# Half-row products, scratch rows in threes and a split query in the second attention of a two-layer block

## The chip, the core and the metric

The program runs on one core of a Trainium2 chip. The metric is device time in microseconds (us) of one execution, lower is better. The engines are named as in the profile: PE (TensorE, with PEld for its weight loads), DVE (VectorE), ACT (ScalarE), POOL (GpSimd) and SP (SyncE), whose queue issues nearly all transfers.

## What is computed

Eight batches of 256 tokens by 256 features go through two layers, each an attention and a gated feed-forward network. The first layer's attention has one head; its network quantises its activations to 16 bits over all tokens. The second layer, which the change is about, begins with a layer norm of `x`, sixteen heads of width 16 without a scale or a mask, and an output projection:

```python
Q = proj(q, Wq, bq)
K = proj(k, Wk, bk)
V = proj(v, Wv, bv)
scores = jnp.einsum('bhqd,bhkd->bhqk', Q, K)
attn = jax.nn.softmax(scores, axis=-1)
out = jnp.einsum('bhqk,bhkd->bhqd', attn, V)
out = out.transpose(0, 2, 1, 3).reshape(B, S, D)
return jnp.einsum('bsd,ed->bse', out, Wo) + bo
```

Queries come from the normed output of layer 0, keys and values from the context. What follows (gate, residual, norm, an 8-bit network) needs a maximum over all tokens, so nothing of the last network starts before the last batch of the attention is through.

## The kernel before

The five engines are programmed by hand, each with its own list in a fixed order; semaphores join them. There is no scheduler. The order around the change is set by three small tables: `AHEAD`, `TENSOR_SIDE` and `VECTOR_SIDE`.

**Exact products from halves.** Keys and queries are held as two f16 parts, high (`KH`) and low (`KL`). A product of a query and a key is the sum of high by high, high by low and low by high. So the parts go through DRAM (`k_scratch`, `q_scratch`) and come back stacked on partitions: `QS` holds 96 rows for a pair of heads, and `KS` holds the same rows for each of the two heads with zeros in the other head's rows (`clear_stack`). Rows 96 to 127 of `QS` hold the negative row maxima of all heads as high and low f16 parts (`place_max`), and those of `KS` a constant pattern that picks the right head (`place_sel`), so that the product comes out with its maximum already taken off.

**The down stage.** For each batch `b` PE runs `down(b)`, 36 products of layer 0's last projection in two halves `q`. Behind it stand the turn of the normed query (`turn_query(b - 1)`, four f32 transposes of `QN`) and `project(b - 2)`, four f32 products with `AT`. DVE adds the residual, takes the statistics, norms the query (`query_norm`) and makes the low part (`query_low`), ACT copies the turned query (`place_query`) and makes the high part (`query_high`). From batch 4 on the stage also takes the maxima of attention batch 0, two units at a place (`FIRST_MAXIMA`).

**The attention bodies.** A body is one batch, in sixteen steps `h`, one a head. `scores(b, u, e)` at L1605 makes the 256 by 256 products of one head of pair `u` (two matmuls of 128x256) in PSUM bank 2 or 3, ACT exponentiates them (`exps`, L1258), and `values` (L1617) multiplies them with `V` in four column quarters, four heads at a time, f32. Beside this `smax` (L1570) makes the products of the **next** batch, one unit at a time, in banks 0 and 1, and DVE takes their maxima (`maxima`, L801); `AHEAD` says how many units stand ahead of each step. After the sixteenth unit DVE splits the maxima (`max_parts`), PE turns them (`max_rows`, L1580), and ACT copies them to the 32 rows for eight pairs in two pieces (`place_max`, L1253). The body's `side` work belongs to the batch before: last values, the copy of the heads (`heads`), their turn, the division by the sum, `out` (L1638), and on DVE `add`, `stats`, `norm` and `maximum`. Bodies 1 to 6 run in hardware loops. Bodies are called 0 to 7 here.

Of the kernel before, what the change touches and what calls it, by code (L numbers as in the profile page):

```python
# [41 lines left out]
AHEAD = (2, 1, 2, 2, 1, 1, 1, 1, 1, 1, 1, 1, 1, 0, 0, 0)  # L42
FIRST_MAXIMA = ((0, 0), (0, 0), (0, 0), (0, 0), (0, 2), (2, 2), (2, 2), (2, 4))
ROWS_AT = 13
PLACE_AT = (13, 14)
PLACED_BY = 1
# [11 lines left out]
TENSOR_SIDE = {0: ("values 2",), 2: ("values 3",), 4: ("heads 0",), 5: ("heads 1",), 9: ("values 0",), 11: ("turn",),  # L58
               12: ("values 1",), 14: ("out 0", "out 1")}
SCALAR_SIDE = {2: ("heads",), 11: ("turn",)}  # L60

VECTOR_SIDE = {0: ("add 0",), 2: ("add 1", "stats 0"), 3: ("stats 1",), 5: ("aggregate",), 7: ("variance", "divide"),
               8: ("scale 0",), 9: ("scale 1",), 12: ("norm 0",), 13: ("norm 1",), 15: ("maximum",)}

# [21 lines left out]
def build(nc, x, ctx, mask, g_x, g_f, w0g, w0u, w0d, wq, bq, wk, bk, wv, bv, wo, bo,  # L90
          clip_x, clip_d, w1g, w1u, w1d, out):
    ds = bass.ds
    q_dram = nc.dram_tensor("q_scratch", [2, D, T], F16).ap()
    k_dram = nc.dram_tensor("k_scratch", [2, D, T], F16).ap()
    with ExitStack() as st:
# [22 lines left out]
        sel = sb("sel", [P, HEADS], F16)  # L118
# [86 lines left out]
        KS = gu(3072, 6144, F16).rearrange("p (z u e k) -> p z u e k", z=3, u=PAIRS, e=2)  # L205
        QS = gu(9216, 3072, F16).rearrange("p (z u q) -> p z u q", z=3, u=PAIRS)
        QN = by_slot(H[:, :, :].rearrange("p t d -> p (t d)")[:, 1536:2560], QT)
        QTr = by_slot(H[:, :, :].rearrange("p t d -> p (t d)")[:, 2560:3584], DC)
# [28 lines left out]
        def scr(dram, part):  # L237

            return dram[part].rearrange("(g p) (b t) -> p b g t", p=P, b=B)
# [4 lines left out]
        def _(sp):  # L244
# [35 lines left out]
            for part, buf in enumerate((KH, KL)):  # L280
                for g in range(DC):
                    sp.dma_start(scr(k_dram, part)[:, :, g, :], buf[:, :, g, :]).then_inc(s_("k_out"), 16)
# [11 lines left out]
            def load_keys(b, slot):  # L294


                for row, part in enumerate((0, 0, 1)):
                    for eo in range(2):
                        src = k_dram[part].rearrange("(u e r) t -> e r u t", e=2, r=DK)[eo, :, :, ds(b * S, S)]
                        at = 32 * row + DK * eo  # L300
                        sp.dma_start(KS[at:at + DK, slot, :, eo, :], src).then_inc(s_(f"stack_in{slot}"), 16)

            def load_queries(b, slot):

                for row, part in enumerate((0, 1, 0)):
# [1461 lines left out]
```

## Time and profile before

| | us |
|---|---|
| three runs, median (lowest to highest) | 467.19 (467.17 to 467.29) |
| the profiled execution, its own time | 467.4 |
| its span in the trace | 465.5 |
| down stage with the maxima of batch 0, about 214 to 268 in the trace | 54 |
| attention bodies 0 to 7, about 269 to 398 | 129 |

The trace counts from the first instruction. An instruction's start plus its length is its end; for PE the ends are modelled, so the distance from one start to the next tells more than a length. A row with "xN" merges N instructions. f32 products are recorded as two instructions each, so "x8" of them are four products.

### The profile page before, as it was taken

Reading aid. Unit: us, or ns where it says so; the run is one execution under the profiler, and the core shown is the slowest. Engines: PE = TensorE matmul, PEld = TensorE weight load, DVE = VectorE, ACT = ScalarE, POOL = GpSimd, SP = SyncE. Lnnn points to the kernel's source line nnn. Section 1 sums busy time; section 2 is a strip of 40 time slices with the busy share of each in tenths; the row PEclk is TensorE's granted clock in tenths of the full one; section 3 lists DMA queues with packets and bytes.
Section 4 is the critical chain, followed back from the end, with each engine's and each line's share of the span. In section 5 each row is a group of like instructions: output and inputs, shape, how many; then the busy total and the mean of one; then the engine's idle time right before and its main releaser. Section 6 shows DMA issues by size and latency. Waiting matters only on the chain.

```text
span 465.5 us, 7799 instructions
## 1 busy us (share of the span) xinstructions
PE 408.7 (88%) x2737; PEld 256.5 (55%) x2737; DVE 365.1 (78%) x754; ACT 327.6 (70%) x470; POOL 139.3 (30%) x120
## 2 busy tenths in 40 slices
PE   2999899789999929988899888999999998869974
PEld 2889688545544404456788653545655554533343
DVE  2779957756877997997878876788898883477997
ACT  4747488686658886878577568787777778429970
POOL 3111199530006777540211104300110100005626
PEclk9999999999999968989999989999999999999999
DMA  8930100603100000000044212122022000000005
GB/s 260 347 117 0 46 0 2 180 29 128 33 3 0 0 0 1 0 1 0 1 131 131 58 39 67 34 68 69 7 63 68 1 0 1 1 0 0 2 0 182
DMA packets 35072, 24.09 MB, mean 52 GB/s; under 512 B 3552, under 2 KB 34400, under 8 KB 34912
## 3 DMA queue, kind: packets, MB, share of 16 engines
q1 hardware_dynamic: 34464, 23.67, 16.7%
q8 instruction: 19, 0.31, 0.3%
q14 instruction: 13, 0.11, 0.1%
q10 hardware_dynamic: 576, 0.00, 0.1%
HBM read 17.37 MB, written 6.29 MB: 51 GB/s over the span
## 4 chain that ended last, share of the span: by engine, by line
PE 57%; DVE 25%; ACT 9%; issue 5%; POOL 2%; DMA 1%; DVEq 0%; SPq 0%; ACTq 0%; POOLq 0%
PE PS L1472 15%; PE PS L1617 7%; PE PS L1570 5%; PE PS L1547 5%; PE PS L1605 4%; DVE GU L801 4%; PE PS L1563 3%; PE PS L1335 3%; PE PS L1381 3%; PE PS L1363 2%; PE PS L1638 2%; DVE gmx L955 2%; PE PS L1395 1%; PE PS L1402 1%; DVE GU L948 1%
## 5 line engine op out<-in xcount | busy, mean ns | idle before, releaser
L801 DVE TENSOR_REDUCE GU<-PS 128x2 f32<-128x512 f32 x128 | 82.2, 681 | 18.0 <-PE PS L1570 16.6
L1472 PE MATMUL PS<-KQ,W 128*128 128x512 f16 x396 | 89.6, 386 | 4.4 <-ACT GU L1174 3.8
L1258 ACT ACTIVATE GU<-PS 128x512 f32<-128x512 f32 x128 | 73.5, 598 | 26.5 <-PE PS L1605 24.8
L1472 PEld LDWEIGHTS PS<-KQ,W 128*128 128x128 f16 x396 | 38.8, 99 | 51.0 <-ACT GU L1174 4.1
L371 POOL TENSOR_TENSOR brstd<-bvare,half 128x2 f32<-128x2 f32 x16 | 11.9, 746 | 160.4 <-DVE bvare L872 105.4
L1010 ACT ACTIVATE GU<-PS 128x512 f32<-128x512 f32 (+1 forms) x64 | 40.0, 657 | 22.0 <-PE PS L1472 11.6
L1570 PE MATMUL PS<-GU 96*128 96x512 f16 x128 | 45.8, 384 | 9.4 <-DVE GU L801 5.7
L1605 PE MATMUL PS<-GU 128*128 128x256 f16 x256 | 48.3, 273 | 1.8 <-ACT GU L1258 1.5
L432 POOL TENSOR_TENSOR GU<-GU 128x1024 int32<-128x1024 int32 x12 | 28.1, 2357 | 32.2 <-DVE GU L706 32.2
L1605 PEld LDWEIGHTS PS<-GU 128*128 128x128 f16 x256 | 22.6, 98 | 21.8 <-ACT GU L1258 7.5
L1547 PE MATMUL PS<-W,GU 128*128 128x256 f16 x288 | 33.1, 272 | 1.4 <-issue 1.4
L1617 PE MATMUL PS<-GU 128*32 128x256 f32 x512 | 34.1, 385 | 0.0
L1547 PEld LDWEIGHTS PS<-W,GU 128*128 128x128 f16 x288 | 28.1, 98 | 6.6 <-issue 1.9
L1570 PEld LDWEIGHTS PS<-GU 96*128 96x128 f16 x128 | 11.9, 97 | 28.7 <-DVE GU L801 21.5
L1408 PE MATMUL PS<-ident 128*128 128x512 f16 x107 | 25.2, 383 | 0.0
L1335 PE MATMUL PS<-ident,GU 128*128 128x128 f32 x112 | 17.3, 295 | 8.7 <-ACT GU L1033 8.3
L1715 PE MATMUL PS<-KQ,W 128*128 128x512 f16 x96 | 22.5, 380 | 2.0 <-DVEq L943 1.5
L667 DVE TENSOR_REDUCE gmx<-GU 128x1 f32<-128x512 f32 x24 | 15.6, 680 | 9.4 <-ACT GU L1010 9.3
L468 POOL TENSOR_TENSOR GU<-GU 128x512 f32<-128x512 f32 x12 | 15.3, 1272 | 18.2 <-ACT GU L1304 18.2
L1617 PEld LDWEIGHTS PS<-GU 128*32 128x32 f32 x512 | 13.4, 109 | 12.3 <-issue 5.3
L1335 PEld LDWEIGHTS PS<-ident,GU 128*128 128x128 f32 x112 | 14.1, 152 | 10.2 <-issue 8.0
L1201 ACT ACTIVATE H<-GU,sc 128x1536 int16<-128x1536 int32 x8 | 12.5, 1574 | 10.0 <-DVEq L775 5.0
(211 smaller groups left out, 861.3 us busy)
## 6 DMA issues: line engine op xcount, KB each, us to landing
GU<-k_scratch SPq DMA_DIRECT2D x48, 64.0 KB, 2.4
GU<-q_scratch SPq DMA_DIRECT2D x24, 128.0 KB, 2.6
k_scratch<-KQ SPq DMA_DIRECT2D x4, 512.0 KB, 5.4
q_scratch<-KQ SPq DMA_DIRECT2D x32, 64.0 KB, 1.7
out<-H SPq DMA_DIRECT2D x16, 128.0 KB, 1.8
GU<-in_ctx SPq DMA_DIRECT2D x4, 256.0 KB, 3.5
GU<-in_mask_BxS_ik SPq DMA_DIRECT2D x1, 1024.0 KB, 7.5
ui<-in_ctx SPq DMA_DIRECT2D x4, 256.0 KB, 5.9
```

The source lines that it names most:

```text
L432: pool.tensor_tensor(GUI[:, k, part], GI[k % 2][:, part], SQ[k % 2][:, part], ALU.mult).then_inc(s_("m_pool"), 1)
L801: dve.tensor_reduce(NMX[:, c, 2 * u:2 * u + 2], bank(at + c).rearrange("p (e k) -> p e k", e=2), AX.X, ALU.max, negate=True).then_inc(s_(" ...
L1010: cp = lambda o, i_: act.activation(o, i_, ACT.Copy)
L1258: act.activation(PT[:, u, e].rearrange("p c q -> p (c q)"), bank(2 + e), ACT.Exp).then_inc(s_("pt_ready"), 1)
L1335: last = pe.transpose(dst[:, c * S + q * P:c * S + q * P + P], src[:, q, c * P:c * P + P], ident[:, :])
L1408: mm(bank(at), ident16[:, :], ident16[:, :].unsqueeze(1).broadcast_to([P, 4, P]), start=True, stop=True)
L1472: last = mm(out_, W0[:, n, wz, d * 768 + j * P:d * 768 + j * P + P], XT[xz][:, d, TW * c:TW * c + TW], start=(e == 0 and d == 0), stop=(e ...
L1547: last = mm(bank(b % 2)[:, q * D:q * D + D], OHL[:, k, at:at + P], W0[:, 2, wz, k * D:k * D + D], start=(n == 0), stop=(n == 17))
L1570: mm(bank(at + c), QS[0:96, slot, u, c * P:c * P + P], KS[0:96, slot, u].rearrange("p e k -> p (e k)"), start=True, stop=True).then_inc(s_ ...
L1605: last = mm(bank(2 + e)[:, k * S:k * S + S], KS[:, slot, u, e, k * P:k * P + P], QS[:, slot, u], start=True, stop=True)
L1617: last = mm(bank(4 + g // 2)[32 * r:32 * r + 32, (g % 2) * S:(g % 2) * S + S], VX[:, z, k, 4 * g + r], PT[:, 2 * g + r // 2, r % 2, k], st ...
L1715: last = mm(bank(2 * (k % 3) + w), W1[:, w, d * 768 + k * P:d * 768 + k * P + P], XT[0][:, d, ds(TW * c, TW)], start=(d == 0), stop=(d == ...
```

## The change

It has six parts.

1. **Half-row stacks.** Each head has its own 48 rows of parts and 2 rows of maxima (`STACK`, `TERMS`): even heads start at partition 0, odd heads at 64. `smax` is now one head, two products 48 rows deep and 256 wide, instead of half the queries of two heads in one product 96 rows deep and 512 wide. `scores` is two products 50 rows deep instead of 128. No zeros and no pattern are needed; the whole of `KS` is set to one instead, so that rows 48 and 49 are ones.
2. **Scratch rows in threes.** The scratch tensors hold the three parts of a row beside each other. A stack is loaded with 2 transfers for the keys and 2 for the queries (before 6 and 3); the stores are 6 for the keys and 6 a batch for the queries (before 4 and 4).
3. **Maxima by DMA.** ACT copies the turned maxima once, 32x256, to `MT` (`copy_rows`); two transfers spread them to the rows of `QS` (`load_rows`), and the first scores of a body wait for `rows_in`.
4. **The query.** POOL splits the weights once and each normed query into f16 halves (`split_query`); the turn is eight f16 transposes and stands in the middle of `down(b)` for batch `b - 2`; a projection is 12 f16 products.
5. **The order of the bodies.** `smax` runs seven units further ahead and writes three banks (0, 1, 5); body 0 makes 23 units, each behind a filler product, bodies 1 to 5 make 16, body 6 makes 9 and body 7 none. `values` is cut into halves of the keys, the copy of the heads and `out` into two. The norm goes from DVE to ACT for batches 0 to 5. Loops are written out.
6. **Ahead of body 0.** The projection of batch 6 and six filler products stand before the first scores, and ACT loads its table there.

```diff
-AHEAD = (2, 1, 2, 2, 1, 1, 1, 1, 1, 1, 1, 1, 1, 0, 0, 0)
+LEAD = 7
+STACK = 3 * DK
+TERMS = STACK + 2
+FIRST_UNITS = (2, 2, 2, 1, 2, 1, 1, 1, 1, 1, 1, 1, 2, 2, 2, 1)
+ROWS_AFTER = (6, 5)
...
+            def load_rows(b):
+
+                sp.wait_ge(s_("mt_sb"), b + 1)
+                for eo in range(2):
+                    row = 64 * eo + STACK
+                    sp.dma_start(QS[row:row + 2, b % 3], MT[96 + eo:128:2, :]).then_inc(s_("rows_in"), 16)
...
+            def split_query(b):
+
+                pool.wait_ge(s_("qn_ready"), b + 1)
+                if b >= 1:
+                    pool.wait_ge(s_("qt_ps"), b)
+                pc.step(pool.tensor_copy(QHL[:, 0], QN[:, b % 2]))
+                pool.tensor_tensor(QHL[:, 1], QN[:, b % 2], QHL[:, 0], ALU.subtract).then_inc(s_("q_split"), 1)
...
-            def smax(b, n, slot, at=0):
+            def smax(b, n, at=0, awake=0):
 
-                u, c = divmod(n, QT)
-                pe.wait_ge(s_("sm_free"), HEADS * b + n + 1)
-                mm(bank(at + c), QS[0:96, slot, u, c * P:c * P + P], KS[0:96, slot, u].rearrange("p e k -> p (e k)"), start=True, stop=True).then_inc(s_("smax_ps"), 1)
+                u, e = divmod(n, 2)
+                rows = slice(64 * e, 64 * e + STACK)
+                to = at + e if b == 0 else bank_of(HEADS * b + n)
+                pe.wait_ge(s_("sm_free"), HEADS * b + n + (b == 0))
+                keep_awake(to, awake)
+                for c in range(QT):
+                    last = mm(bank(to)[:, c * S:c * S + S], QS[rows, b % 3, u, c * P:c * P + P], KS[rows, b % 3, u], start=True, stop=True)
+                last.then_inc(s_("smax_ps"), 1)
...
-                    last = mm(bank(2 + e)[:, k * S:k * S + S], KS[:, slot, u, e, k * P:k * P + P], QS[:, slot, u], start=True, stop=True)
+                    last = mm(bank(2 + e)[:, k * S:k * S + S], KS[rows, b % 3, u, k * P:k * P + P], QS[rows, b % 3, u], start=True, stop=True)
```

In a body from 1 on, PE's row around the turn of the heads was this before (L1605 scores, L1617 values, L1570 maxima of two heads, L1335 the turn):

```order
L1603 REGISTER_ALU
L1605 MATMUL PS<-GU 128x256 x2
L1617 MATMUL PS<-GU 32x256 x8
L1569 REGISTER_ALU
L1570 MATMUL PS<-GU 128x512
L1603 REGISTER_ALU
L1605 MATMUL PS<-GU 128x256 x2
```

And it is this now (L1689 scores, L1646 maxima of one head, L1702 values, L1657 and L1394 the turns of the maxima and of the heads, L1727 `out`):

```order
L1702 MATMUL PS<-GU 32x256 x8
L1689 MATMUL PS<-GU 128x256 x2
L1646 MATMUL PS<-GU 128x256 x2
L1689 MATMUL PS<-GU 128x256 x2
L1646 MATMUL PS<-GU 128x256 x2
L1657 MATMUL PS<-ident,GU 128x128 x2
L1394 MATMUL PS<-ident,GU 128x128 x4
L1689 MATMUL PS<-GU 128x256 x2
L1646 MATMUL PS<-GU 128x256 x2
L1689 MATMUL PS<-GU 128x256 x2
L1646 MATMUL PS<-GU 128x256 x2
L1727 MATMUL PS<-AT,GU 128x256 x2
```

Scores and maxima alternate, a pair of heads at a time, and after each pair stands one group of other work, eight groups a body where there were four of values and the rest between.

In the down stage PE had this row for a batch from 5 on (L1547 down, L1335 turn, L1563 projection):

```order
L1570 MATMUL PS<-GU 128x512 x2
L1547 MATMUL PS<-W,GU 128x256 x18
L1570 MATMUL PS<-GU 128x512 x2
L1547 MATMUL PS<-W,GU 128x256 x18
L1335 MATMUL PS<-ident,H 128x128 x4
L1563 MATMUL PS<-H,AT 128x256 x4
```

Now (L1608 down, L1620 turn, L1632 projection):

```order
L1646 MATMUL PS<-GU 128x256 x4
L1608 MATMUL PS<-W,GU 128x256 x18
L1646 MATMUL PS<-GU 128x256 x4
L1620 MATMUL PS<-ident,H 128x128 x8
L1608 MATMUL PS<-W,GU 128x256 x18
L1632 MATMUL PS<-H,AT 128x256 x12
```

The turn moved from behind the second half of `down` to ahead of it, and belongs to a batch earlier.

At the start of body 0 PE had, from the turned maxima (L1580) on:

```order
L1580 MATMUL PS<-ident,GU 128x128 x2
L1570 MATMUL PS<-GU 128x512 x2
L1605 MATMUL PS<-GU 128x256 x2
L1563 MATMUL PS<-H,AT 128x256 x4
L1570 MATMUL PS<-GU 128x512
```

Now, with the filler products at L1467:

```order
L1657 MATMUL PS<-ident,GU 128x128 x2
L1467 MATMUL PS<-ident 128x512 x3
L1632 MATMUL PS<-H,AT 128x256 x12
L1467 MATMUL PS<-ident 128x512 x4
L1646 MATMUL PS<-GU 128x256 x2
L1467 MATMUL PS<-ident 128x512
L1646 MATMUL PS<-GU 128x256 x2
L1689 MATMUL PS<-GU 128x256 x4
```

The projection moved ahead of the first scores, and a filler stands ahead of each unit.

## Rows read from the trace of the kernel before

**Rows 1.** The page's head.
```profile
span 465.5 us, 7799 instructions
```

**Rows 2.** Busy time by stretch: engines PE, PEld, DVE, ACT, POOL, then clock.
```profile
222.00:264.70 42.70, 39.88 (x306) 33.23 (x304) 35.92 (x85) 30.39 (x27) 7.08 (x11) 1.00 0.32 88
...
268.50:272.60 4.10, 4.01 (x12) 2.94 (x13) 2.37 (x6) 2.78 (x3) 0.39 (x2) 0.59 0.22 64
...
268.80:288.10 19.30, 16.78 (x104) 9.25 (x102) 12.78 (x25) 13.17 (x24) 2.76 (x3) 0.91 0.15 44
320.27:336.34 16.07, 15.25 (x135) 8.65 (x134) 14.23 (x32) 12.55 (x21) 1.43 (x3) 1.00 0.19 51
384.50:398.30 13.80, 12.35 (x120) 6.78 (x124) 4.32 (x14) 10.97 (x20) 0.69 (x1) 1.00 0.01 1
```

**Rows 3.** Groups by line in one body, 313.54 to 329.62: busy, mean, idle before.
```profile
L801 DVE TENSOR_REDUCE GU<-PS 128x2 f32<-128x512 f32 x17 | 10.9, 677 | 1.6 <-PE PS L1570 1.4
L1258 ACT ACTIVATE GU<-PS 128x512 f32<-128x512 f32 x17 | 9.8, 597 | 3.1 <-PE PS L1605 2.8
...
L875 DVE TENSOR_SCALAR H<-X,bmv,brstd x2 | 0.7, 407 | 0.0
```

**Rows 4.** PE's instructions in order of time, bodies 2, 3 and 7's end.
```profile
314.70 0.38 PE L1605 MATMUL PS<-GU 128*128 128x256 f16 x2
314.92 0.38 PE L1570 MATMUL PS<-GU 96*128 96x512 f16 x1
315.14 0.38 PE L1605 MATMUL PS<-GU 128*128 128x256 f16 x2
...
322.99 0.38 PE L1605 MATMUL PS<-GU 128*128 128x256 f16 x2
323.30 1.07 PE L1617 MATMUL PS<-GU 128*32 128x256 f32 x16
324.31 0.60 PE L1570 MATMUL PS<-GU 96*128 96x512 f16 x2
...
325.93 0.60 PE L1629 MATMUL PS<-ident,GU 128*128 128x128 f32 x4
326.37 0.38 PE L1570 MATMUL PS<-GU 96*128 96x512 f16 x1
...
398.12 1.93 PE L1617 MATMUL PS<-GU 128*32 128x256 f32 x32
```

**Rows 5.** The chain that ended last, pieces in order: start, length.
```profile
80.07 1.66 DVE KQ L589 x4
...
95.48 1.01 ACT KQ L1131
...
264.85 1.74 PE PS L1563 x8
...
269.47 3.35 PE PS L1563 x8
...
318.05 1.73 PE PS L1638 x8
```

**Rows 6.** ACT's instructions ahead of the first exponential.
```profile
266.61 0.84 ACT L1212 ACTIVATE KQ<-PS,bqk 128x256 f16<-128x256 f32 x2 [2.93 <-PE PS L1563]
267.47 1.93 ACT L1253 ACTIVATE GU<-PS 32x1024 f16<-32x1024 f16 x2
269.55 1.28 ACT L1258 ACT_TABLE_LOAD   x1 [0.15 <-PE PS L1605]
```

**Rows 7.** Transfers by line: count, size, median time to landing.
```profile
GU<-q_scratch SPq DMA_DIRECT2D x24, 128.0 KB, 2.6
k_scratch<-KQ SPq DMA_DIRECT2D x4, 512.0 KB, 5.4
q_scratch<-KQ SPq DMA_DIRECT2D x32, 64.0 KB, 1.7
```

**Rows 8.** The page's groups: a GpSimd operation on 128x512.
```profile
L468 POOL TENSOR_TENSOR GU<-GU 128x512 f32<-128x512 f32 x12 | 15.3, 1272 | 18.2 <-ACT GU L1304 18.2
```

More of the change, by code:

```diff
@@ L56, with units_at, bank_of @@
 W0_BANKS = (0, 1, 4, 5, 0, 1, 2, 3, 6, 6, 6, 6)
[L58 to L63, printed above, removed]
+TENSOR_SIDE = (("values 2 1", "values 3 0"), ("values 3 1",), ("heads 0", "heads 1"), ("values 0 0", "values 0 1"),
+               ("values 1 0", "values 1 1"), ("turn",), ("out 0 0", "out 0 1"), ("out 1 0", "out 1 1", "values 2 0"))
+OF_THIS = ("values 0 0", "values 0 1", "values 1 0", "values 1 1", "values 2 0")
+LAST_QUERIES = {1: "turn", 2: "project 0", 3: "project 1"}
+SCALAR_SIDE = {3: ("copy 1",), 9: ("copy 0",), 11: ("turn",), 12: ("norm 0",), 13: ("norm 1",)}
+VECTOR_SIDE = {1: ("add 0",), 2: ("add 1", "stats 0"), 3: ("stats 1",), 5: ("aggregate", "variance"), 6: ("divide", "scale 0"),
+               7: ("scale 1",), 14: ("maximum",)}
+def units_at(b, h):
+    first = HEADS * (b + 1)
+    if b == 0:
+        at = first + sum(FIRST_UNITS[:h])
+        return list(range(at, at + FIRST_UNITS[h]))
+    return [first + LEAD + h] if first + LEAD + h < HEADS * B else []
+def bank_of(unit):
+    return (0, 1, 5)[(unit - HEADS) % 3]
 class Chain:
@@ L336, in _ @@
                 load_queries(b, b % 3)
+                load_rows(b - 1)
+            load_rows(B - 1)
             for t in range(NT):
@@ L905, in _ @@
             dve.sem_inc(s_("dg_ready"), 1)
[L906 to L907 removed]
+            vbody(0, queries=True)
+            vbody(1)
             dve.wait_ge(s_("bo_added"), 4)
[L909 to L913 removed]
+            for b in range(2, B):
+                vbody(b)
             for what in LATE[:4]:
@@ new lines, in pbody @@
+            def pbody(b):
+                for u in range(PAIRS):
+                    if u == 0:
+                        next_maxima(b, 0)
+                    scores(b, u, 0)
+                    if u > 0:
+                        next_maxima(b, 2 * u)
+                    scores(b, u, 1)
+                    next_maxima(b, 2 * u + 1)
+                    if u == ROWS_AFTER[b > 0] and b + 1 < B:
+                        if b > 0:
+                            pe.wait_ge(s_("on_ready"), QT * b)
@@ L1693, in _ @@
             keep_awake(0, 2)
-            for what in ("out 0", "out 1"):
+            for what in ("out 0 0", "out 0 1", "out 1 0", "out 1 1"):
                 side(7, what, last_out=5)
```

357 lines of the change are left out of this document (193 added, 164 removed).

## The prediction

> **What bounds the kernel now.** The stretch view comes first. A middle body (320.27 to 336.34) lasts 16.07 us; PE shows 15.25 busy, DVE 14.23, ACT 12.55 [rows 2]. PE's figure is made of modelled ends, so I add up its work from starts instead. Scores of one head take 0.22 us (314.70 to 314.92), a maximum unit 0.22 (314.92 to 315.14), the turn of half the heads 0.44 (325.93 to 326.37) [rows 4], `out` 1.73 [rows 5]. Eight value products cost 0.86 (1.93 for 32 records less 1.07 for 16), but from the scores ahead of them to the products behind them they hold PE 1.32 us (322.99 to 324.31), of which the scores are 0.22: so 0.24 goes into entering and leaving the column quarters, about 0.12 a change of shape [rows 4]. A body is 16 x 0.22 + 16 x 0.22 + 4 x 0.86 + 3 x 0.44 + 1.73 + 0.1 (the turned maxima) = 13.6, plus 8 changes x 0.12 = 1.0, together 14.6 us. DVE: 14.23 busy, with 1.4 of waits for PE on L801, which come where `AHEAD` is zero [rows 2, 3]. So PE and DVE take turns: neither is full, and the 16.07 is DVE's 14.2 plus its gap. ACT, 12.55, follows. A gain needs both PE and DVE to shrink or to be uncoupled.
>
> The down stage is PE's: 39.88 of 42.70 [rows 2]. Body 0 takes 19.3 us from first to first scores, with the clock at 0.59 of full at its start, so mostly at the 1.2 GHz level, after PE had stood behind ACT's copies; a projection there took 3.35 us against 1.74 just before [rows 2, 5, 6]. Body 7, 13.8 us, is ACT's [rows 2].
>
> **Bodies 1 to 5.** DVE loses the two norms, 0.8 us [rows 3]: 14.23 - 0.8 = 13.4. Own bubbles between its operations (16.07 - 14.23 - 1.4 = 0.4) stay, and the aggregate now has the variance right behind it, 0.2 more by the same kind of bubble: 14.1 us if never starved. The lead of seven units and the third bank remove what starved it: one unit now stands at every step. ACT: two copies of 1024 columns (1.93 together, [rows 6]) become one of 256, for which half of a 512-column pass, 0.4, is a bound from above; two norms come in at about 0.5 each. 12.55 - 1.9 + 0.4 + 1.0 + 0.2 (one more copy's start) = 12.3. PE: work stays 13.6, as two products of 256 columns stand for one of 512. Two unknowns. First, whether products on lower and upper row halves run together. They alternate in twos, scores low, scores low, unit high, unit high, and starts keep their order, so at best the second of one pair overlaps the first of the next: 16 overlaps x 0.11 = 1.7 us off, at worst 0. The trace has only column quarters, which do run four at once: eight f32 products in 0.86 [rows 4], while four full-width ones take 1.73 [rows 5]. I take the full overlap, as that is the nearest row. Second, the changes of shape: 8 become 17 (eight groups a body, `out` and values touching once). Five value groups cost 5 x 0.24 = 1.2. The other seven changes, between half rows and full width, cost 0 to 0.12, I take half: 0.4. PE is 13.6 - 1.7 + 1.2 + 0.4 = 13.5. So DVE leads with 14.1. Before, a body stood 1.5 above PE's sum and 1.2 above what DVE needed; with the looser coupling I leave 0.9: 15.0 a body. **5 x (15.0 - 16.07) = -5.4.** Bounds: 14.2 gives -9.4; PE without overlap and 0.12 for each change is 15.6, plus 0.5 of waits about 16.1, gives 0.
>
> The Trainium skill, TensorEngine Tiling, section Tiling Modes, says that a change of tiling mode drains the engine, and that different tiles load and multiply in parallel. The 0.24 us at each value group agree with the first. By that rule the seven row changes would cost the full 0.12 too, and a body's PE sum would be 13.9 instead of 13.5; still under DVE's 14.1.
>
> **Maxima by transfer.** The wait is new, and behind it stand the body's first scores, then its whole row. The copy comes after exponential 11. Then two issues and a landing: 1.7 us for a small store, 2.6 for a stack load [rows 7], plus about 0.5 for the second issue: 2.3 to 3.2 from the copy. The first scores of the next body need exponential 14 anyway: three exponentials of 0.6 [rows 3], the turn copy 0.6 and two norms 1.0, 3.4 after the copy. So it is hidden, by 0.2 to 1.1. Cost 0; if the landing is 1 us later, up to 0.8 a boundary.
>
> **Body 6 and 7, tail.** Body 6 has 9 units: DVE falls to 14.1 - 7 x 0.64 = 9.6, PE to 13.5 - 7 x 0.11 to 0.22 = 12.4, ACT stays 12.3: about 13.6, **-2.5**. Body 7 keeps ACT's 12.3 against 13.8: 13.3, **-0.5**. At the end three value halves instead of four (0.4) and half the heads' copy (0.4): **-0.8**.
>
> **Down stage.** A projection goes from 1.74 to 12 x 0.11 = 1.3 [rows 4, 5]; the turn is taken at the 0.44 of four f32 transposes [rows 4]. Five projections save 2.2. The 16 units of batch 0 overlap in pairs, 8 x 0.11 = 0.9 off, but bring 16 changes of shape, 0 to 1.9, take 1.0. POOL's split is two 128x512 operations, at 1.27 each 2.5 us from above [rows 8]; the first turn therefore waits for it in the middle of `down(2)`, which takes back what the earlier start of `down(2)` gave; later ones have a batch of time. SP's six stores instead of four put the first query stack about 0.5 to 1 us later, and the units in front of `down(5)` wait for it: +1. Sum -1.1, DVE, 35.92 of 42.70, allows it [rows 2]: **-1.1**, range -2.5 to +1. The key stores are six instead of four, 2 to 3 us more at 5.4 us to landing [rows 7]; they start at 81.7 and ACT's copy that waits for them starts at 95.48 [rows 5]. By this they end near 94: cost 0, with 1 us of cover.
>
> **Body 0.** The query's high part (0.84) and the copy no longer have 1.93 and the 1.28 of the table load behind them in series [rows 6], 2.3 to 3.2 of transfer stand there instead: the first exponential comes 0.4 earlier, **-0.4**. PE no longer pays 3.35 for a cold projection. But it carries 23 units with a filler of 0.22 each; 21 of them after the first scores: 21 x 0.44 + 3.5 scores + 0.45 turn + 1.3 projection + 5 halves x 0.43 + 0.1 = 16.7, three value groups' changes 0.7, and 42 changes around fillers at 0 to 0.12: 17.4 to 22.4, by the same half, 0.06, 19.9; DVE has 21 x 0.64 and 2 x 0.9 and is below. Against 19.3: **+0.6**; bounds -1.9 and +3.1. What speaks for the fillers is the cold projection, which they are there to prevent.
>
> **Sum.** -5.4 - 2.5 - 0.5 - 0.8 - 1.1 - 0.4 + 0.6 = -10.1. The profiled execution took 467.4 with a span of 465.5 [rows 1], so 1.9 lies outside it and stays; the median of the runs is 0.2 below it. 467.2 - 10.1 = **457.1 us**.
>
> **Rivals.** *Changes of shape eat the overlap.* If half rows do not overlap and each change costs 0.12, a body is 16.1 (0), body 0 is +3.1, the down stage +1, body 6 and 7 give -1.5, the tail -0.8, the start -0.4: +1.4, **468.6**, slower. It speaks for it that a column change costs 0.24 a group; against it that four quarters run at once. It decides where a middle body passes about 15.8. The skill's sentence on draining is the same rule. *Rows late.* If the transfer lands at 4 us, each of seven boundaries stalls PE up to 0.8: 457.1 + 5.6 = **462.7**. The trace's landings under 2.7 us speak against it. *DVE full.* If shape changes between row halves and full width are free and DVE never starves, bodies take 14.2 and body 0 17.5: 457.1 - 4.0 - 2.4 = **450.7**. *No coupling gained.* DVE starves as before and only its norms leave: 16.07 - 0.8 = 15.3: **458.6**, inside the forecast.
>
> **How the numbers follow.** Forecast, 452.5 to 461: 0.6 (0.1 of it without the coupling). Rows late or a partial loss, 461 to 466: 0.16. Shape changes win, above 466: 0.14, 0.1 of it slower than 468.1 and 0.04 within 0.9 of before. DVE full, below 452.5: 0.1. The range of 8 in 10 is 450.5 to 466. Within 0.2% (0.9 us) is about what a measurement of this kernel can tell from no change. Faster 0.86, same 0.04, slower 0.10.
>
> **What would show it.** Middle bodies near 15 us with DVE the fullest engine; starts of scores and units 0.65 us apart for four pairs of products instead of 0.87; a clock of full speed from 264 on; no wait of the first scores for a transfer over 0.2; body 6 below 14. Wrong it would be if starts show no overlap, if PE idles after every filler or group, or if POOL's split holds the turns.

## The result and the profile after

The changed kernel takes **461.06 us** in the median of four runs (460.17 to 461.30); the kernel before, run beside it on the same chip, 467.24 (467.17 to 470.40). The ratio is 0.9852 (95% interval 0.9813 to 0.9890), a gain of 1.5%. The forecast of 457.1 with its range of 450.5 to 466.0 had the sign and held the time, but it is 4 us too low, and the gain came from other places than the sum says. The profiled execution took 461.3 with this span (before [rows 1]); the page's head:

```profile
span 459.5 us, 7979 instructions
```

I cut both executions at the same marks on PE: first product of the down stage, first scores of each body, turn of the last heads, first gate product of the last network, end.

| stage | before | after | forecast | measured |
|---|---|---|---|---|
| up to the down stage | 214.46 | 214.70 | 0 | +0.2 |
| down stage and start, to the first scores | 54.56 | 58.15 | -1.1 - 0.4 | **+3.6** |
| body 0 | 19.10 | 21.08 | +0.6 | **+2.0** |
| bodies 1 to 5 | 80.38 | 70.70 | -5.4 | **-9.7** |
| body 6 | 15.97 | 14.15 | -2.5 | -1.8 |
| body 7 to the turn of its heads | 16.73 | 15.24 | -0.5 - 0.8 | -1.5 |
| turn of the heads to the first gate product | 16.01 | 15.94 | 0 | -0.1 |
| the last network | 48.29 | 49.54 | 0 | **+1.3** |
| sum | 465.5 | 459.5 | -10.1 | -6.0 |

Four terms missed by over 1 us, the largest two with opposite signs: the down stage by +5.1, bodies 1 to 5 by -4.3. That the sum came out within 4.1 is in part luck. The stretch view of the changed kernel (columns as in [rows 2]: length, then PE, PEld, DVE, ACT, POOL busy, clock, share and rate of the DMA engines):

```profile
214.70:272.85 58.15, 52.31 (x475) 41.50 (x476) 47.11 (x112) 32.58 (x35) 21.48 (x28) 0.97 0.37 77
...
244.62:249.00 4.38, 4.38 (x28) 2.61 (x29) 2.72 (x6) 1.04 (x2) 0.00 (x0) 0.61 1.21 194
272.85:293.93 21.08, 21.08 (x158) 8.25 (x160) 16.25 (x29) 11.79 (x21) 5.99 (x6) 1.00 0.19 56
...
333.04:347.25 14.21, 13.64 (x151) 7.13 (x151) 13.60 (x30) 11.28 (x23) 1.79 (x5) 1.00 0.32 58
```

The middle body is 14.21 us instead of 16.07. DVE's largest group, beside that of [rows 3]:

```profile
L856 DVE TENSOR_REDUCE GU<-PS 128x2 f32<-128x512 f32 x17 | 11.1, 683 | 0.5 <-PE PS L1646 0.3
```

DVE's maxima waited 1.6 us in a body, nearly all of it for PE, and wait 0.5 in this one. How PE got ahead of DVE is in its instructions in order of time (scores L1689, maxima L1646, `out` L1727; compare [rows 4]):

```profile
334.03 0.28 PE L1689 MATMUL PS<-GU 50*128 50x256 f16 x1
334.04 0.28 PE L1646 MATMUL PS<-GU 48*128 48x256 f16 x1
334.15 0.27 PE L1689 MATMUL PS<-GU 50*128 50x256 f16 x1
334.16 0.37 PE L1646 MATMUL PS<-GU 48*128 48x256 f16 x2
334.27 0.27 PE L1689 MATMUL PS<-GU 50*128 50x256 f16 x1
334.38 0.27 PE L1646 MATMUL PS<-GU 48*128 48x256 f16 x1
334.38 0.27 PE L1689 MATMUL PS<-GU 50*128 50x256 f16 x1
334.58 1.13 PE L1727 MATMUL PS<-AT,GU 128*128 128x256 f32 x4
```

PE's list has here four pairs, two products each: scores on the lower row half, a unit on the upper, scores on the upper, a unit on the lower. In the trace the halves run side by side: a product of the second pair (334.04) starts 0.01 us behind the first of the first pair (334.03) and ahead of that pair's second (334.15). Eight products take 0.55 us from the first start to that of `out`, 0.11 of it for the change of shape, where one after the other they would take 8 x 0.11 = 0.87. So a group that waits for nothing saves 0.43, and eight such groups would save 3.5 us a body, not 1.7. Not all of them do: in the body before (322.01 to 336.22) three groups took 0.55, two 0.61 to 0.64, two 0.98 and one 1.38, as DVE or ACT then held PE up. How much of the 3.5 was taken is in the first experiment. The Trainium skill, TensorE: Matmul & The Clock Gate, Part 3: Packing small matmuls, has matrix products start and end strictly in program order; these rows, of products on different row halves, differ, and the measurement decides.

In the down stage PE stood still once, and its products behind the stall took 3.43 us (start to start) instead of 1.96 (238.33 to 240.29):

```profile
238.33 2.13 PE L1608 MATMUL PS<-W,GU 128*128 128x256 f16 x18
240.29 1.47 PE L1632 MATMUL PS<-H,AT 128*128 128x256 f16 x12
244.62 0.40 PE L1646 MATMUL PS<-GU 48*128 48x256 f16 x4 [2.85 <-DMA GU<-q_scratch]
244.95 3.50 PE L1608 MATMUL PS<-W,GU 128*128 128x256 f16 x18
248.38 0.61 PE L1646 MATMUL PS<-GU 48*128 48x256 f16 x4
```

The chain names what it stood for, from the first store of query stack 0 to the landing of its load (start, length):

```profile
235.07 0.34 SPq L334
...
237.35 2.63 DMA q_scratch<-KQ
...
240.36 4.21 DMA GU<-q_scratch
```

While that load was under way the DMA engines were busy for 0.95 of the time (last but one number):

```profile
240.36:244.57 4.21, 1.41 (x13) 1.01 (x11) 2.08 (x7) 2.77 (x3) 2.06 (x3) 1.00 0.95 158
```

When the kernel before loaded the same stack it was 0.47 (237.90 to 241.00). Its queue issued the three loads here:

```profile
237.90 1.55 SPq L307 DMA_DIRECT2D GU<-q_scratch  x3
```

Its first store was issued at 234.84, the last landed at 237.88, and the last load at 241.47: 6.6 us in all. The changed kernel took 244.57 - 235.07 = 9.5 us for the same bytes. Of the 2.9 more, 0.9 is the issue of two more stores, 1.0 the landing of the last store (2.63 instead of 1.68) and 1.0 the loads, two of 192 KB instead of three of 128. That is the wait of 2.85. The traffic behind the load is not shown to be the cause of its 4.21: the page gives 4.6 as the median landing of the 16 loads of this kind. Why the last store landed late is open.

### The profile page after: what moved, and what is told of

The parts are those of the page before. It is cut to its first block, busy times and chain, and to the rows that moved or that the text cites. A ratio compares the mean times of both kernels' runs of the same rounds, so it can differ in the third digit from the quotient of the medians.

```text
span 459.5 us, 7979 instructions
## 1 busy us (share of the span) xinstructions
PE 406.1 (88%) x2962; PEld 245.1 (53%) x2962; DVE 361.7 (79%) x742; ACT 310.2 (68%) x480; POOL 157.7 (34%) x147
## 4 chain that ended last, share of the span: by engine, by line
PE 50%; DVE 30%; ACT 7%; issue 6%; DMA 3%; POOL 2%; SPq 1%; DVEq 0%; POOLq 0%; ACTq 0%
PE PS L1531 15%; DVE GU L856 5%; PE PS L1608 3%; PE PS L1727 3%; PE PS L1646 3%; PE PS L1702 3%; PE PS L1467 3%; PE PS L1440 3%; PE PS L1689 3%; PE PS L1422 2%; PE PS L1394 2%; DVE gmx L1005 2%; PE PS L1454 2%; PE PS L1461 2%; DVE GU L998 1%
## 5 line engine op out<-in xcount | busy, mean ns | idle before, releaser
L1309 ACT ACTIVATE GU<-PS 128x512 f32<-128x512 f32 x128 | 70.9, 600 | 24.2 <-PE PS L1689 24.1
L1060 ACT ACTIVATE GU<-PS 128x512 f32<-128x512 f32 (+1 forms) x80 | 44.4, 580 | 22.9 <-PE PS L1531 11.6
L1646 PE MATMUL PS<-GU 48*128 48x256 f16 x256 | 43.4, 275 | 4.8 <-DMA GU<-q_scratch 2.9
L1689 PE MATMUL PS<-GU 50*128 50x256 f16 x256 | 40.8, 273 | 0.7 <-DMA GU<-GU 0.2
L1467 PE MATMUL PS<-ident 128*128 128x512 f16 x140 | 36.8, 384 | 0.0
L1608 PE MATMUL PS<-W,GU 128*128 128x256 f16 x288 | 34.8, 279 | 1.4 <-issue 1.4
L1702 PE MATMUL PS<-GU 128*32 128x256 f32 x512 | 35.5, 386 | 0.0
L1608 PEld LDWEIGHTS PS<-W,GU 128*128 128x128 f16 x288 | 28.2, 100 | 6.1 <-issue 2.5
L1689 PEld LDWEIGHTS PS<-GU 50*128 50x128 f16 x256 | 16.9, 94 | 22.8 <-ACT GU L1309 16.4
L1394 PE MATMUL PS<-ident,GU 128*128 128x128 f32 x112 | 17.4, 296 | 9.0 <-ACT GU L1083 8.6
L1646 PEld LDWEIGHTS PS<-GU 48*128 48x128 f16 x256 | 14.8, 94 | 17.5 <-issue 8.5
L393 POOL TENSOR_TENSOR brstd<-bvare,half 128x2 f32<-128x2 f32 x10 | 7.9, 788 | 45.3 <-DVE bvare L557 26.1
L1467 PEld LDWEIGHTS PS<-ident 128*128 128x128 f16 x140 | 13.7, 100 | 16.5 <-issue 4.3
L1702 PEld LDWEIGHTS PS<-GU 128*32 128x32 f32 x512 | 12.8, 109 | 13.3 <-issue 8.4
```

The lines of the kernel that those rows point to most:

```text
L1060: cp = lambda o, i_: act.activation(o, i_, ACT.Copy)
L1309: act.activation(PT[:, u, e].rearrange("p c q -> p (c q)"), bank(2 + e), ACT.Exp).then_inc(s_("pt_ready"), 1)
L1394: last = pe.transpose(dst[:, c * S + q * P:c * S + q * P + P], src[:, q, c * P:c * P + P], ident[:, :])
L1467: mm(bank(at), ident16[:, :], ident16[:, :].unsqueeze(1).broadcast_to([P, 4, P]), start=True, stop=True)
L1608: last = mm(bank(b % 2)[:, q * D:q * D + D], OHL[:, k, at:at + P], W0[:, 2, wz, k * D:k * D + D], start=(n == 0), stop=(n == 17))
L1646: last = mm(bank(to)[:, c * S:c * S + S], QS[rows, b % 3, u, c * P:c * P + P], KS[rows, b % 3, u], start=True, stop=True)
```

## The experiments

Where an experiment is said to gain or lose in a stage, it is by the marks above in its own profile; down stage means the whole row "to the first scores". The kernel before gave 465.8 to 471.3 in the runs beside them, so own medians and stages tell more than the ratios. The changed kernel was not run again beside them. What stands ahead of the down stage, which all but one of the experiments (all 128 rows) leave as it is, took 213.5 to 216.1 us in the profiles. So a difference of 1 us between medians says little, and the stages carry the argument.

### What shortened the bodies

**All 128 rows in scores and maxima.** Scores and maxima read all partitions, so that no two products can share the array and nothing changes shape around them. The true scores are left out: the stacks are cleared where no row of theirs stands, and the exponent is scaled down.

```diff
-                rows = slice(64 * e, 64 * e + STACK)
+                rows = slice(0, P)
...
-                rows = slice(64 * e, 64 * e + TERMS)
+                rows = slice(0, P)
```

> Scores and maximum units use all 128 rows, so both heads of a pair are summed and the maxima are not taken off (the exponential gets a factor of 0.05 to stay finite): the attention's values are not computed. Count, width and order of the products stay, but no two of them can lie on different row halves, and they do not change PE's shape against full-width work. Three extra clears of the query stack stand on ACT ahead of the bodies. Theory A, running lower and upper halves at once is what makes room on PE: PE's sum of a body is 13.6 plus 1.2 for the value groups, 14.8, and bodies 1 to 5 go from 14.2 to 15.2 to 16. Theory B, DVE's lighter list and the lead of seven units alone set the 14.2: they stay at 14.2 to 14.4.

Measured: 466.68 us (464.39 to 467.77), ratio 0.9958 (0.9924 to 0.9993). Body 0 and a middle body:

```profile
272.05:290.93 18.88, 18.20 (x159) 11.46 (x159) 16.24 (x30) 11.77 (x21) 5.79 (x5) 1.00 0.22 63
321.80:337.27 15.47, 15.16 (x153) 10.09 (x151) 13.74 (x29) 11.39 (x22) 1.80 (x5) 1.00 0.32 52
```

and DVE's maxima in that middle body:

```profile
L856 DVE TENSOR_REDUCE GU<-PS 128x2 f32<-128x512 f32 x16 | 10.5, 686 | 1.6 <-PE PS L1647 1.5
```

The middle body rises from 14.21 to 15.47, as Theory A had it. PE is the fullest engine (15.16) and DVE waits 1.5 for it again. A product itself takes the same 273 ns in the mean. From start to start, over bodies 2 to 5, PE spends 7.96 us a body on scores and units instead of 6.25, and 7.51 instead of 7.97 on the rest. So of the 3.5 us that the overlap could save, the changed kernel took 1.7, and gave back 0.5 in the other work, where the changes of shape fall. Of the 1.86 us that a body gained, 1.26 hang on the half rows, the overlap less its changes of shape, and 0.6 on the rest. Body 0, where a full-width filler stood between half-row products, goes the other way: 18.88 instead of 21.08. There the changes of shape cost more than the overlap gave.

**The norms back on DVE.**

```diff
-SCALAR_SIDE = {3: ("copy 1",), 9: ("copy 0",), 11: ("turn",), 12: ("norm 0",), 13: ("norm 1",)}
+SCALAR_SIDE = {3: ("copy 1",), 9: ("copy 0",), 11: ("turn",)}
...
-               7: ("scale 1",), 14: ("maximum",)}
+               7: ("scale 1",), 12: ("norm 0",), 13: ("norm 1",), 14: ("maximum",)}
```

> The two norms of batches 0 to 5 go back from ACT to DVE, at steps 12 and 13. DVE was 13.6 of 14.2 us busy in a body. Theory A, DVE bounds the bodies: each of bodies 2 to 7 that has the norms grows by their 0.7 to 0.8 us, all but the last, which has slack, so the kernel grows by 3 to 4.5 us to 464 to 465.5. Theory B, PE or ACT bounds them: no more than 1 us in all.

Measured: 461.27 us (460.78 to 461.77), ratio 0.9852 (0.9783 to 0.9922), as the changed kernel.

```profile
331.30:345.59 14.29, 13.72 (x154) 7.17 (x151) 14.04 (x32) 10.42 (x21) 1.81 (x5) 1.00 0.35 58
```

A middle body grows by only 0.08: Theory B, as DVE alone is not the bound. The chains show why. In the changed kernel the chain of a middle body runs through DVE and passes to PE behind the turned maxima, where it stays for the rest of the body:

```profile
331.34 0.27 PE PS L1657 x2
```

With the norms on DVE it stays on DVE for the whole body, and each of the two norms takes 0.32 of it:

```profile
332.84 0.32 DVE H L929
```

So DVE with the norms needs the 14.29, now busy for 14.04 of it, and without them about 14.29 - 0.64 = 13.65 (an estimate from these pieces). The changed kernel's 14.21 stands 0.56 above that, the part that still hangs on PE. The norms' move to ACT is worth 0.1 a body.

### Why the down stage grew

**Later keys.** The keys of stacks 1 and 2 are loaded behind the query stores of batches 1 and 2.

```diff
+                if keys:
+                    sp.wait_ge(s_("stacks_clear"), b + 1)
+                    load_keys(b, b)
...
-            for b in range(1, 3):
-                sp.wait_ge(s_("stacks_clear"), b + 1)
-                load_keys(b, b)
-            first_queries(1)
-            first_queries(2)
+            first_queries(1, keys=True)
+            first_queries(2, keys=True)
```

> The changed kernel, but the DMA queue issues the keys of stacks 1 and 2 behind the query stores of batches 1 and 2, not right behind the load of query stack 0. Theory A (transfers collide: the query load that PE waits 2.85 us for takes 4.2 us to land, against 2.6 for such loads before, because six key transfers go out right behind it): the load lands in 2.6 to 3.4 us, PE's wait shrinks to 1.3 to 2.1, the clock stays nearer to full in the 4 us behind it, and the first scores of body 0 come 1.0 to 2.5 us earlier; median 458.6 to 460. Theory B (the load is late because its own stores land late and because it has 96 rows of short pieces): it still takes 4 us, wait 2.5 to 3.0, median 461 +- 0.6.

Measured: 461.80 us (458.48 to 464.04), ratio 0.9837 (0.9757 to 0.9916).

```profile
243.58 0.40 PE L1646 MATMUL PS<-GU 48*128 48x256 f16 x4 [2.80 <-DMA GU<-q_scratch]
```

The wait stays (2.80), the stage too (58.18). The load landed in 3.87 us instead of 4.21, where Theory A had 2.6 to 3.4. Theory A falls as far as it blamed those key loads: they are worth about 0.3 of the landing. Six stores now take their place behind the load, so contention as such is not ruled out.

**Later units.** The first two units of batch 0 are taken out of `down(4)`, and places behind it get three instead of two; the wait for the stack moves into the middle of `down(5)`.

```diff
-FIRST_MAXIMA = ((0, 0), (0, 0), (0, 0), (0, 0), (0, 2), (2, 2), (2, 2), (2, 4))
+FIRST_MAXIMA = ((0, 0), (0, 0), (0, 0), (0, 0), (0, 0), (2, 3), (2, 3), (2, 4))
```

> The first two maximum units of batch 0 move from behind down(4) to the places behind down(5) and down(6), three at a place instead of two, and with them PE's wait for the first stack; no work is added or removed. Theory A, the 2.85 us wait for the queries' transfer and the fall of the clock that follows it (down's half taking 3.43 us for 1.97) are why the stage before the bodies came out 3.6 us later than before instead of 1.5 us earlier: the first scores come 3 to 4.3 us earlier, near 269.2 in the trace, the clock stays full, the kernel at 457 to 458. Theory B, DVE bounds the stage with its seven to eight operations a batch and only fills the hole: the first scores come less than 1.5 us earlier.

Measured: 461.28 us (460.88 to 463.82), ratio 0.9846 (0.9777 to 0.9915).

```profile
246.30 0.40 PE L1648 MATMUL PS<-GU 48*128 48x256 f16 x4 [1.74 <-DMA GU<-q_scratch]
...
252.25 0.39 PE L1648 MATMUL PS<-GU 48*128 48x256 f16 x2 [1.39 <-DVE GU L856]
```

The wait shrinks to 1.74, but a third unit at one place has no free bank and waits 1.4 for DVE, here and again at 260.58. The stage is 58.57: the stall moved, it did not go. Neither theory is decided by this run, as it brought waits of its own.

**Fillers in the stall.** Twelve filler products ahead of the wait.

```diff
                 if b == 4:
+                    keep_awake(2, 12)
                     pe.wait_ge(s_("stack_in0"), 64)
```

> The changed kernel with 12 filler products (0.21 us each) ahead of the wait for query stack 0, in the stall of 2.85 us. They can't shorten the wait; they tell what the fall of the clock behind it costs. Theory A (the clock falls because PE stood idle, and the fall costs 1.5 us): the 18 products of the down projection behind it take 2.0 instead of 3.43, granted clock 1.0 there, the bodies start 1.4 us earlier, median 459.6. Theory B (the down stage is bound by DVE or the DMA behind it, so PE's slow products are hidden): products faster, start of the bodies unchanged within 0.4, median 461.

Measured: 459.14 us (458.83 to 459.39), ratio 0.9785 (0.9727 to 0.9843).

```profile
243.97 0.39 PE L1646 MATMUL PS<-GU 48*128 48x256 f16 x4 [0.16 <-DMA GU<-q_scratch]
244.30 2.14 PE L1608 MATMUL PS<-W,GU 128*128 128x256 f16 x18
```

The stack comes no earlier, but the 18 products take 2.07 us, and the stage falls from 58.15 to 56.48. Theory A: the slow clock behind the stall cost 1.7 us by itself.

**The first stack in two parts.** The three stores of the first eight heads go first, and their rows are loaded behind these three.

```diff
-                for row, buf in enumerate((KH, KL, KH)):
-                    for g in range(DC):
-                        sp.dma_start(scr(q_dram, row, g)[:, ds(b * S, S)], buf[:, b, g]).then_inc(s_("q_out"), 16)
+                for g in range(DC):
+                    for row, buf in enumerate((KH, KL, KH)):
+                        sp.dma_start(scr(q_dram, row, g)[:, ds(b * S, S)], buf[:, b, g]).then_inc(s_("q_out" if b + g else "k_out"), 16)
...
+                if b == 0:
+                    sp.wait_ge(s_("k_out"), 144)
+                    for e in range(2):
+                        sp.dma_start(QS[64 * e:64 * e + STACK, 0, 0:4], stack(q_dram, e, 0)[:, 0:4]).then_inc(s_("rows_in"), 16)
```

> The changed kernel, but the first query stack is loaded in two parts: the three stores of its first eight heads go first, and their rows are loaded behind these three alone; the other eight heads follow. No work is left out; two more DMAs are issued. Theory A (PE waits at the first unit for a chain of six stores one after the other, 2.73 us of issue, their landing and the load's): the load of the first part is issued 1.2 to 1.8 us earlier and lands sooner, the wait of 2.85 us falls to 0.5 to 1.6, and with less idle time the clock keeps or falls for a shorter time; the bodies start 1.0 to 2.8 us earlier by the down stage's length (58.15 us to 55.4 to 57.1), median 458.5 to 460. Theory B (the DMA engines are full there, so the landing takes as long as there are bytes under way): the first part lands hardly earlier, wait 2.3 to 3.0, median 461 +- 0.6.

Measured: **456.96 us** (455.96 to 460.05), ratio 0.9742 (0.9683 to 0.9800). The queue's instructions and PE's:

```profile
236.49 2.71 SPq L334 DMA_DIRECT2D q_scratch<-KQ  x6
239.25 1.89 SPq L341 DMA_DIRECT2D GU<-q_scratch  x2
...
243.13 0.40 PE L1657 MATMUL PS<-GU 48*128 48x256 f16 x4
243.46 2.14 PE L1617 MATMUL PS<-W,GU 128*128 128x256 f16 x18
```

The whole stage:

```profile
216.13:269.76 53.63, 50.66 (x474) 40.85 (x474) 46.90 (x112) 32.44 (x35) 21.48 (x28) 1.00 0.37 84
```

PE waits no more, the clock is 1.00 in the whole stage, and it takes 53.63: 4.5 less, the wait of 2.85 and the 1.7 of the clock. From first store to data in place it was 9.5 us; here, for the first half, at most 243.13 - 236.49 = 6.6. Theory A is right, with more than it asked for (55.4 to 57.1). With the stall gone the stage is 0.9 shorter than before (54.56). It was one late transfer that turned a gain into a loss.

### What the fillers do in body 0

**No fillers.**

```diff
-                    smax(ahead, n, awake=1 if b == 0 else 0)
+                    smax(ahead, n, awake=0)
```

> The 23 filler products inside body 0 are left out, nothing else. Body 0 took 21.1 us from first scores to first scores of body 1, with the clock at full speed; each filler holds PE for 0.32 us, its own 0.21 and 0.11 of a change of shape. Theory A, the fillers are pure cost and PE is what bounds body 0: body 0 shrinks by 3 to 4 us to what DVE needs, about 17.5, and the kernel to about 457.5. Theory B, they hold the clock up: without them the granted clock of body 0 falls below 0.9 in at least one stretch, and body 0 stays at 20 us or grows; the kernel is at 460 to 463.

**Fillers on half the rows.** The filler uses the 64 rows of the unit that follows.

```diff
-                keep_awake(to, awake)
+                for _ in range(awake):
+                    mm(bank(to), ident16[64 * e:64 * e + 64, :], ident16[64 * e:64 * e + 64, :].unsqueeze(1).broadcast_to([64, 4, P]), start=True, stop=True)
```

> The changed kernel, but the 23 fillers of body 0 use 64 rows, those of the unit that follows, so that no filler changes the shape of the array. Theory A (in body 0 PE is busy all the time and each filler costs its 0.21 plus 0.11 of a change of shape, and the products of the two halves could run together): the fillers run beside the scores of the other half, body 0 falls from 21.08 to 17.5 to 19.5 with the clock full, body 1 stays at 13.8 to 14.2, median 458 to 459.8. Theory B (half of the array is not enough to keep the clock, as without fillers): body 0 near 19.3 and body 1 near 15.5 with the clock fallen in between, median 461 to 462.3.

**Half as many fillers.** 12 of 23 are left.

```diff
-                    smax(ahead, n, awake=1 if b == 0 else 0)
+                    smax(ahead, n, awake=1 - unit % 2 if b == 0 else 0)
```

> The changed kernel with a filler only ahead of every second unit of body 0 (12 of 23 left, or 11). Without any, body 0 took 19.26 instead of 21.08 and body 1, with the clock fallen, 15.54 instead of 13.81. Theory A (each filler costs 0.32 us of a full PE down to the bound of the other engines, and half as many still keep the clock): body 0 at 19.0 to 19.8, body 1 at 13.8 to 14.2, clock 1.0 in both; from the first scores to the turn of the heads at the end 119.3 to 120.2 instead of 121.17, median 459 to 460. Theory B (the clock falls as without fillers, in body 0 or at its end): 120.8 to 121.4, median 461 to 462.3.

Measured: no fillers 462.29 us (460.92 to 462.74), ratio 0.9862 (0.9792 to 0.9933); half rows 460.81 (458.96 to 462.64), 0.9807 (0.9745 to 0.9870); half as many 460.21 (458.91 to 462.85), 0.9802 (0.9744 to 0.9861). Bodies 0 and 1, without fillers:

```profile
273.13:292.39 19.26, 17.55 (x138) 7.91 (x139) 15.62 (x29) 11.39 (x21) 5.58 (x5) 0.76 0.21 61
292.39:307.93 15.54, 15.04 (x152) 7.61 (x150) 11.62 (x21) 10.53 (x20) 5.54 (x5) 0.86 0.32 57
```

with fillers on half the rows, body 0:

```profile
274.49:295.48 20.99, 19.81 (x159) 10.36 (x159) 15.90 (x29) 11.73 (x21) 6.50 (x6) 0.73 0.20 57
```

with half as many:

```profile
273.52:292.03 18.51, 17.48 (x149) 7.40 (x149) 15.91 (x30) 11.79 (x21) 5.57 (x5) 1.00 0.22 64
292.03:305.84 13.81, 13.30 (x149) 7.00 (x149) 11.35 (x21) 10.42 (x20) 5.58 (x5) 1.00 0.34 63
```

and of the same kernel the first scores of body 1:

```profile
292.03 0.40 PE L1689 MATMUL PS<-GU 50*128 50x256 f16 x4 [0.22 <-DMA GU<-GU]
```

Without fillers body 0 gains 1.8 and body 1 loses 1.7 to the clock: nothing in sum. Half-row fillers kept PE busy for 19.81 of 20.99 us, and the clock fell all the same (0.73): theory B, though body 0 is longer than its 19.3. Half as many keep it at 1.00 in both bodies and take 2.6 us off body 0, 0.23 for each of the 11 left out: theory A there. The scores of body 1 wait 0.22 for the rows by transfer: that is next in line. From the first scores to the last turn of the heads it is 118.61 instead of 121.17. Its median is only 0.9 below the changed kernel's. In its profile the down stage, which this edit does not touch, was 1.6 longer (its stall was 3.15) and the last network 1.3.

In the changed kernel a step between filler and unit shows the price of a change of shape; starts of fillers (L1467) and units in turn:

```profile
271.65 0.39 PE L1646 MATMUL PS<-GU 48*128 48x256 f16 x2
271.97 0.39 PE L1467 MATMUL PS<-ident 128*128 128x512 f16 x1
272.30 0.39 PE L1646 MATMUL PS<-GU 48*128 48x256 f16 x2
272.85 0.40 PE L1689 MATMUL PS<-GU 50*128 50x256 f16 x4 [0.16 <-DMA GU<-GU]
```

A unit is two products, 0.21 us, and the filler behind it starts 0.32 after it; a filler is 0.21 and the unit starts 0.33 after it. So each change costs about 0.11, in both directions. The Trainium skill, TensorEngine Tiling (Array Packing), section Tiling Modes, says that a change of mode drains the engine; by that rule, the trace agrees.

### What the last network lost

**Fillers ahead of the last network.** 16 more, in PE's idle time.

```diff
-            keep_awake(0, 8)
+            keep_awake(0, 13)
             across(6)
-            keep_awake(0, 7)
+            keep_awake(0, 10)
             turn_x8(0)
+            keep_awake(0, 2)
             turn_x8(1)
+            keep_awake(0, 6)
```

> The changed kernel with 16 more filler products in PE's idle time ahead of the last network (5 before the first exchange of maxima, 3 behind it, 2 between the turns, 6 ahead of the first gate product). Theory A (the last network lost 1.2 to 1.8 us against before because the clock was at its low level when its products began): granted clock 1.0 from the first products, the first four take 1.0 instead of 1.87, median 459.6 to 460.2. Theory B (it is bound by the row maxima and roundings of DVE and the stores): same end within 0.4, median 461.

Measured: 460.08 us (459.65 to 460.89), ratio 0.9802 (0.9744 to 0.9860). First gate products of the kernel before:

```profile
417.21 1.02 PE L1715 MATMUL PS<-KQ,W 128*128 128x512 f16 x4 [1.51 <-DVEq L943]
```

of the changed kernel:

```profile
409.96 1.87 PE L1804 MATMUL PS<-KQ,W 128*128 128x512 f16 x4 [1.51 <-DVEq L993]
```

and with the fillers:

```profile
410.43 1.02 PE L1804 MATMUL PS<-KQ,W 128*128 128x512 f16 x4 [0.22 <-DVEq L993]
```

The wait is the same 1.51 before and after; the clock differs. The last network takes 48.37 us with the fillers, 48.29 before, and in the profiles without them 49.54 (changed kernel), 50.83 (no fillers in body 0), 50.82 (half as many), 50.54 (later keys), but also 48.36 (half rows), 48.34 (all rows) and 48.31 (stack in two parts). So the same code runs at the full clock from its start in some profiles and not in others. What decides it is not shown. All three profiles with the fillers, this one and the two below, have it at 48.3 to 48.4, against three of the ten kernels without them. Theory A; 1.2 to 2.5 us hang on it. The median is 1.0 below the changed kernel's. In this profile body 6 was 1.2 longer, at clock 0.63 in 374 to 378, which takes back what the last network gained.

### All three together

The first kernel unites the stack in two parts, half as many fillers and those ahead of the last network, by the diffs above. The second leaves a filler ahead of every fourth unit only:

```diff
-                    smax(ahead, n, awake=1 - unit % 2 if b == 0 else 0)
+                    smax(ahead, n, awake=1 if b == 0 and unit % 4 == 0 else 0)
```

> The changed kernel with three edits that each took time off in a stage of its own: the first query stack loaded in two parts, a filler only ahead of every second unit of body 0, and 16 fillers in PE's idle time ahead of the last network. Theory A (each acts in its stage and they add up): down start to first scores 53.6 us (58.15 in the changed kernel), first scores to the turn of the heads 118.6 (121.17), first gate product to the end 48.3 (49.54); span 452 to 453, median 453.5 to 455. Theory B (DVE, ahead of PE in body 0 only as long as PE is slow, is the bound once the stack comes earlier, or the clock falls where it did not): one of the stages keeps its old time, median 456 to 458.

> As the run with all three edits, but a filler only ahead of every fourth unit of body 0 (6 left of 23). Theory A (the other engines bound body 0 now, at about its length without fillers, and the clock is kept by the few that are left): within 0.5 us of the run with all three, granted clock 1.0 in body 0. Theory B (the clock falls, as without fillers): first scores to the turn of the heads 120 to 121.2 instead of 118.6, median 1.5 to 2.5 us longer. Theory C (each filler still costs its 0.32): 0.5 to 1.8 us shorter.

Measured: **452.96 us** (452.01 to 455.19), ratio 0.9669 (0.9619 to 0.9718), and 454.09 (453.26 to 456.10), ratio 0.9702 (0.9653 to 0.9751). Both beat the kernel before and, by intervals that do not touch, the changed one. Stages of the first: 53.97, then 119.74 to the last turn of the heads, 15.95, and 48.34. Its bodies 0 and 1:

```profile
267.67:286.28 18.61, 17.81 (x150) 7.41 (x150) 15.81 (x29) 11.79 (x21) 5.67 (x5) 0.97 0.22 63
286.28:301.12 14.84, 14.33 (x151) 7.35 (x149) 11.53 (x21) 10.43 (x20) 5.46 (x5) 0.92 0.35 59
```

and of the second:

```profile
268.09:285.49 17.40, 15.15 (x143) 6.85 (x144) 15.46 (x29) 11.64 (x21) 5.63 (x5) 0.92 0.23 68
285.49:300.88 15.39, 14.89 (x151) 7.51 (x150) 11.90 (x22) 10.51 (x20) 5.53 (x5) 0.87 0.33 57
```

The gains add up in the down stage and the last network. With the bodies they come to 6.8 us; the other 1.0 of the profile's 7.8 lies ahead of the down stage, in code that was not touched. In body 1 the clock fell here (14.84 instead of 13.81), with the very fillers that had kept it when the body began 6 us later; so theory B holds for 1.0 us. With a quarter of the fillers body 0 is 1.2 shorter and body 1 0.6 longer. The profile is 0.2 shorter and the median 1.1 longer, with ranges that overlap. How many are best was not settled.

## Why the forecast came out as it did

- **What bounds the kernel** was read rightly: PE and DVE took turns, and a gain came from uncoupling them.
- **Bodies 1 to 5: the mechanism was right, the sizes were off.** "Starts keep their order, so at best the second of one pair overlaps the first of the next" failed. The two halves run side by side, which could save 3.5 us a body instead of 1.7. The changes of shape cost 0.11 each, not 0.06, for seven of them 0.4 more. DVE's 14.1 looks right beside the measured 14.21, but that is luck: DVE needs about 13.65, so the bubbles added to its busy time were 0.45 too much. The coupling on top of it is 0.56, not 0.9, as PE runs further ahead. Hence 14.2 a body, the lower bound I had given (body 1 took 13.8), and -9.7 instead of -5.4.
- **Down stage: one term mis-sized.** "The first query stack about 0.5 to 1 us later, ... +1". The order of events was right, the price was 4.5: the six stores took 2.73 us to issue instead of 1.8, the last of them 2.63 to land and the load 4.21, where I knew 1.7 and 2.6 from [rows 7]. The 2.6 was for loads of 128 KB; the new ones are of 192 KB. PE stood for 2.85, and the clock behind it cost 1.7 more, which no term had. Up to the projection of batch 5 the other terms hold: without the stall (stack in two parts) that stretch is 48.0 us (216.13 to 264.16) against 50.2 before (214.46 to 264.68), so -2.2 where the forecast without its +1 has -2.1.
- **Body 0: changes of shape at half price.** 42 x 0.05 more is 2.1, against a miss of 1.4 (+2.0 instead of +0.6). The bound given was +3.1. The fillers did what they are for. Half as many did it too, but not where the stage began 6 us earlier.
- **Rows by transfer: right.** The first scores of body 0 came 0.16 after their wait began; the rows' two issues and landing took from 269.99, the end of the copy, to 272.85, 2.9 us (forecast 2.3 to 3.2). No later body of the changed kernel waited over 0.2.
- **The start: -0.4 had the wrong mark.** It was a term for the first exponential, while body 0's sum begins at the first scores. From the start of the projection of batch 5 (264.68 before, 267.22 now) to the first exponential it is 6.1 to 6.2 us in both, so nothing was gained. But the first scores now stand right ahead of the exponential, with a table load no longer between them. Before:

```profile
269.02 0.45 PE L1605 MATMUL PS<-GU 128*128 128x256 f16 x2
270.85 0.60 ACT L1258 ACTIVATE GU<-PS 128x512 f32<-128x512 f32 x1
```

and now, behind the scores at 272.85:

```profile
273.33 1.08 ACT L1309 ACTIVATE GU<-PS 128x512 f32<-128x512 f32 x2 [0.98 <-PE PS L1689]
```

From that projection to the first scores it is 5.6 us instead of 4.3: +1.3 where the sum had -0.4. These 1.7 are what the stage without its stall (-0.9) lacks against the forecast (-2.5).
- **Bodies 6, 7 and tail:** -3.8 forecast, -3.4 measured.
- **Last network: a step left out.** Nothing there was changed, and it lost 1.3 as the clock was at its low level when its products began.

Of the rivals, the one with DVE full has the number of the bodies (14.2), but not by its conditions: the changes of shape are not free, and DVE still waits 0.5 for PE. The changes did cost nearly the full 0.12 of the rival that ends slower, but not at the expense of the overlap, which went beyond my best case.

## What to carry to other kernels

Two streams of products, here 48 and 50 rows deep, on different row halves can hide each other wholly, if neither waits and nothing full-width stands between them; each full-width product between them costs its own time and two changes of shape. What such an overlap brings ends where the next engine is full: here half of it was taken. When a store and a load back become an engine's next input, count the chain to the last landing under the traffic of that stretch, and cut it so that the first consumer waits only for its own part. A stall of PE is priced with what the clock takes behind it, and fillers are worth their time only in the number that keeps the clock.

## What the runs showed of the hardware

- Products on the lower and upper row half start out of program order (334.03, 334.04, 334.15 above): eight of 256 columns took 0.44 us, one after the other 0.87.
- A change between half rows and full width costs 0.11 us in each direction; into column quarters and out it was 0.24 for both [rows 4].
- A load of 192 KB from `q_scratch` took 4.21 us to land with the DMA engines 0.95 busy, and 4.6 in the median of 16; loads of 128 KB took 2.6 in the median before [rows 7], and the parts of 96 KB, four of them, 2.3.
- PE busy with products on half the rows for 94% of body 0 had a mean clock of 0.73, while full-width fillers of the same number held 1.00. In the middle bodies of the changed kernel, where half-row products alternate with full-width work, it stayed 1.00.
- The same code in the last network began at either level of the clock (1.2 or 2.4 GHz) in profiles of kernels that differ only ahead of it: 48.3 to 50.8 us.
